# Softmax maxima of attention jobs: another order of issue in a graph and attention kernel

### Which function is being tuned?

```python
q = jnp.einsum('bnsd,neod->bneso', sx, wq)
k = jnp.einsum('bnsd,nod->bnso', sx, wk)
v = jnp.einsum('bnsd,nod->bnso', sx, wv)
scores = jnp.einsum('bnesd,bntd->bnest', q, k) * d ** 0.5 + causal
att = jax.nn.softmax(scores, axis=-1)
qkv = jnp.einsum('bnest,bntd->bnesd', att, v)
out = jnp.transpose(qkv, (0, 1, 3, 2, 4)).reshape(b, nh, s, ne * d)
gs = jax.nn.softmax(jnp.einsum('bnsf,nef->bnse', out, gate_w) + gate_b[None, :, None, :], axis=-1)
mixed = jnp.einsum('bnsed,bnse->bnsd', out.reshape(b, nh, s, ne, d), gs)
```

### What was edited?

The maxima and totals are no longer placed job by job while the list is built. After the loop, a pass from the last max unit to the first gives each a planned length of 1.6 times its cost, with the end of a job's last unit at 7.5 us before the job's first score (6.5 before); a unit that finds no room runs over into the time of the job before. A second pass, forwards, keeps each unit behind the loading of its job's queries (`loaded`) and 0.3 us behind the unit before it. A total is placed 1.6 us behind its maximum, or just ahead of the maximum after next where that comes sooner. The transposition and the DMA of the row of maxima move from 5.7, 5.1 and 4.5 us to 6.7, 6.1 and 5.5 us ahead of the first score, and the earliest begin of a job's maxima moves from 1 us behind the first score of the job before to 7.5 us ahead of it.

```diff
@@ -96,7 +96,9 @@
                         (7, "pre_norm"), (10, "pre_store")):
             at(t0 + d, name, b)
 
-    start, end, ready = {}, {}, {}
+    start, end, ready, loaded = {}, {}, {}, {}
+    SPREAD = 1.6
+    ROW = 7.5
     for f, (b, lo, hi) in enumerate(BLOCKS):
         a = gathered(T * b + hi - 1) + 10.5
         for d, name in ((-12, "row_load"), (-6, "xn_t"), (-5.6, "xn_c"), (0.3, "agg_t"), (0.8, "agg_c"), (2, "gnn"),
@@ -111,17 +113,13 @@
             for d, name in ((0, "q"), (0.5, "q_hi"), (2, "q_lo"), (3, "q_store"), (6, "qk_load")):
                 at(q + d, name, j)
             units = MAXU[max_from[j]:max_from[j + 1]]
-            begin = max(q + 10, start.get(j - 1, 0) + 1)
+            begin = max(q + 10, start.get(j - 1, 0) - ROW)
             need = sum(k * cols * 0.00125 + 0.3 for _, _, _, k, cols, _ in units)
-            start[j] = max(end.get(j - 1, 0), begin + need + 6.5)
-            room = start[j] - 6.5 - max(begin, start[j] - 6.5 - 2.5 * need)
-            for u in range(len(units)):
-                t = start[j] - 6.5 - room * (len(units) - u) / len(units)
-                at(t, "max", max_from[j] + u)
-                at(t + 1.6, "total", max_from[j] + u)
-            at(start[j] - 5.7, "row_t", j)
-            at(start[j] - 5.1, "row_c", j)
-            at(start[j] - 4.5, "row_in", j)
+            start[j] = max(end.get(j - 1, 0), begin + need + ROW)
+            loaded[j] = q + 10
+            at(start[j] - ROW + 0.8, "row_t", j)
+            at(start[j] - ROW + 1.4, "row_c", j)
+            at(start[j] - ROW + 2.0, "row_in", j)
             at(start[j] + 1, "rep_load", j)
             t = start[j]
             for g in range(group_from[j], group_from[j + 1]):
@@ -139,6 +137,20 @@
         for n in range(NH):
             at(t + 18.2 + 1.8 * n, "gt", NH * f + n)
             at(t + 19.6 + 1.8 * n, "og", NH * f + n)
+
+    latest, t = {}, end[NJ - 1]
+    for u in reversed(range(len(MAXU))):
+        j, _, _, k, n_cols, _ = MAXU[u]
+        t = min(t, start[j] - ROW) - SPREAD * (k * n_cols * 0.00125 + 0.3)
+        latest[u] = t
+    begins, t = [], 0
+    for u, (j, *_) in enumerate(MAXU):
+        t = max(t + 0.3, latest[u], loaded[j])
+        begins.append(t)
+    for u, t in enumerate(begins):
+        at(t, "max", u)
+
+        at(min([t + 1.6] + [x - 0.01 for x in begins[u + 2:u + 3]]), "total", u)
     TAIL = (("t_load", -4), ("t_yc", 0), ("t_a1", 1.2), ("t_v1", 3.5), ("t_a2", 4.1), ("t_d1", 7),
             ("t_a3", 8.5), ("t_h1", 11), ("t_a4", 11.6), ("t_d2", 13.5), ("t_h2", 15.5), ("t_a5", 16.1),
             ("t_d3", 18), ("t_zc", 20), ("t_a6", 20.6), ("t_v2", 24), ("t_a7", 24.6), ("t_d4", 27.5),
```

### What does the profiler show before the change?

One profiled execution on the slowest core, in us unless ns is written; L12 is line 12 of the kernel. 1 busy time (PEld: TensorE's weight loads), 2 busy tenths in 40 slices (PEclk: granted clock), 3 DMA queues, 4 the chain that ended last, 5 costly groups with the idle time before them and its releaser, 6 DMA issues.

```text
span 2830.9 us, 33847 instructions
## 1 busy us (share of the span) xinstructions
PE 2061.4 (73%) x10811; PEld 1035.6 (37%) x10811; DVE 1877.7 (66%) x2739; ACT 1685.7 (60%) x3928; POOL 1603.4 (57%) x1632
## 2 busy tenths in 40 slices
PE   0014758878787778878887787887788788888895
PEld 0002324434343434434343343433344343444342
DVE  6997768765878568865876657795765455544551
ACT  0003537665667548756675656785677566766683
POOL 6674577773577637754575435676467756660000
PEclk9995758876789669967798878997789787888896
DMA  4446565575366555664455554566546645553110
GB/s 98 89 101 138 112 127 123 116 133 125 83 137 128 109 116 115 142 114 124 86 130 124 106 124 91 106 138 123 100 110 122 117 111 96 110 103 98 41 36 16
DMA packets 203210, 305.80 MB, mean 108 GB/s; under 512 B 44597, under 2 KB 103417, under 8 KB 203033
## 3 DMA queue, kind: packets, MB, share of 16 engines
q0 software_dynamic: 51200, 104.96, 26.7%
q1 hardware_dynamic: 151832, 198.68, 24.9%
HBM read 239.48 MB, written 62.95 MB: 107 GB/s over the span
## 4 chain that ended last, share of the span: by engine, by line
PE 33%; DVE 23%; POOL 14%; issue 11%; ACT 10%; DMA 8%; SPq 2%; ACTq 0%; DVEq 0%; POOLq 0%
POOL fetched L518 14%; PE MX L797 7%; PE PVO L840 6%; DVE mx L1032 6%; PE G L824 5%; ACT MX L631 4%; DVE top L978 4%; DVE score L980 4%; DMA q_st<-mrow 2%; DVE fetched L990 2%; PE PVO L737 2%; ACT probs L620 2%; PE MX L804 2%; PE G L782 2%; DMA q_cols<-q_hl 1%
## 5 line engine op out<-in xcount | busy, mean ns | idle before, releaser
L518 POOL DMA_INDIRECT fetched<-table,index x1600 | 1590.6, 994 | 929.4 <-issue 478.1
L1032 DVE TENSOR_REDUCE mx<-MX 128x1 fp32r<-128x640 f32 (+6 forms) x704 | 718.0, 1025 | 597.4 <-PE MX L804 594.3
L620 ACT ACTIVATE probs<-G 128x512 f32<-128x512 f32 (+1 forms) x1216 | 679.3, 578 | 543.7 <-PE G L827 380.2
L631 ACT ACTIVATE MX<-MX,mx 128x128 f32<-128x128 f32 (+7 forms) x1024 | 735.1, 721 | 148.4 <-DVE mx L1032 142.5
L824 PE MATMUL G<-q_st,k_st 97*128 97x512 f32 (+3 forms) x1536 | 619.5, 455 | 133.4 <-DMA q_st<-mrow 48.6
L797 PE MATMUL MX<-k_st,q_st 96*128 96x512 f32 (+3 forms) x1536 | 560.9, 452 | 191.2 <-ACT MX L631 143.7
L797 PEld LDWEIGHTS MX<-k_st,q_st 96*128 96x128 f32 x1536 | 296.8, 229 | 307.4 <-ACT MX L631 204.6
L737 PE MATMUL PVO<-still 128*128 128x256 bf16 x1391 | 401.8, 289 | 0.0
L840 PE MATMUL PVO<-probs,v_sb 128*32 128x512 f32 (+3 forms) x3072 | 383.6, 576 | 19.3 <-ACT probs L620 19.2
L824 PEld LDWEIGHTS G<-q_st,k_st 97*128 97x128 f32 x1536 | 302.3, 216 | 240.4 <-DMA q_st<-mrow 61.0
L978 DVE MAX8 top<-score 128x8 f32<-128x1024 f32 x256 | 312.6, 1221 | 2.8
(11 more groups left out here) (152 smaller groups left out, 1656.8 us busy)
## 6 DMA issues: line engine op xcount, KB each, us to landing
q_st<-q_cols SPq DMA_DIRECT2D x192, 256.0 KB
adj_t<-in_adj SPq DMA_DIRECT2D x64, 512.0 KB
q_cols<-q_hl SPq DMA_DIRECT2D x64, 512.0 KB, 3.5
fetched<-table,index POOLq DMA_INDIRECT x1600
rep<-sx_cols SPq DMA_DIRECT2D x256, 64.0 KB
k_st<-sx_cols SPq DMA_DIRECT2D x192, 64.0 KB
sx_cols<-sx_hl SPq DMA_DIRECT2D x16, 512.0 KB, 4.6
xa<-in_x SPq DMA_DIRECT2D x8, 512.0 KB
```

The lines of the kernel that those rows point to most:

```text
L518: pool.indirect_dma_start(fetched[k % 2][:, r, :], None, table[k // T][:, :], bass.IndirectOffsetOnAxis(ap=index[:, k % IDX, r:r + 1], axi ...
L620: act.activation(probs[k % NP][:, 0:ne * w], gbank("score", k)[:, 0:ne * w], ACT.Exp)\
L631: last = act.activation(MX[k % 2][:, base:base + n_cols], MX[k % 2][:, base:base + n_cols], ACT.Exp, bias=mx[j % 2][:, e, t:t + 1].bitcast ...
L1032: dve.tensor_reduce(mx[j % 2][:, e0:e0 + ne, t], src, AX.X, ALU.max, negate=True).then_inc(mx_dve, 1)
```

### How fast was the old version?

| what | before |
|---|---|
| median of 3 runs | 2831.84 us |
| the profiled execution's own time | 2833.02 us |
| its span in the trace | 2830.9 us |
| mean granted TensorE clock | 0.818 |
| TensorE (PE) busy | 2061.4 us, 73% |
| VectorE (DVE) busy | 1877.7 us, 66% |
| ScalarE (ACT) busy | 1685.7 us, 60% |
| GpSimd (POOL) busy | 1603.4 us, 57% |

### What was expected?

It took three engines with in-order queues side by side as the bound, TensorE the fullest, its idle time winnable. 2832 - 23 - 28 + 20 = 2801 us, stated as 2803, with 2760 to 2856 us for 8 in 10.

### Faster or slower?

The kernel now needs 1.4% more time.

The changed kernel took 2873.1 us (median of 4 runs, 2866.89 to 2874.6) beside 2833.61 us for the kernel before: a ratio of 1.0141, 95% interval 1.011 to 1.0172. It is 1.4% slower, some 40 us.

What follows compares the result with a forecast made beforehand.

Steps and rivals of the forecast that it cites:

- The row of maxima, 48.6 us of waits: At a job's first score, TensorE's waits for the row's DMA: sending it one planned microsecond sooner takes off 23 us.
- An even pace: At TensorE's waits for totals that free a maxima bank: pacing maxima by their size gives back 28 of 143.7 us.
- The waits for loads (k_st) stay: At TensorE's waits for k_st: these 46.2 us come from loading and do not change.
- 10 us for maxima bunched behind their loads: At the change from short to long jobs, several maxima bunch because their queries must load first: 10 us charged.
- 10 us for what returns as waits on VectorE and ScalarE: On VectorE and ScalarE, part of the saving returns as waits: 10 us charged.
- The strongest way to the other side: Bunched maxima block TensorE's queue; waits for totals grow 57 us, row returns 23: 2866 us; slower by over 0.5%: 0.22.

### Why was the prediction wrong?

The prediction was 2803 us, faster, and the kernel took 2873.1 us. The changed kernel has three parts: the row of maxima is sent one planned microsecond sooner; a job's maxima may begin 7.5 us ahead of the first score of the job before, not 1 us behind it (the early begin); and they are spaced by 1.6 times their cost (the pace), not in equal steps. **The main cause of the outcome: the change lets the maxima of a job reach TensorE's in-order queue before the job's queries and keys have been loaded, and everything behind them stands still; TensorE's waits for loads rose from 46.2 to 124.3 us, while the earlier row gave back 40.6 us and the waits for totals gave nothing.** That leaves 39.8 us, and 40 us were measured; all of TensorE's idle time together grew by 34.0 us, so that the agreement is this close is in part luck.

The strongest test is a crossing. With the loads planned 5 us earlier and the maxima left where the change put them, the waits at the short jobs fell from 61.1 to 1.6 us and the kernel took 0.9782 of the time of the kernel before. The same earlier loads in the old order gave 0.9876. So where the loads are late, the new order is 1.4% slower than the old; where they are early, it is about 1% faster (0.9782 / 0.9876 = 0.990; with the two intervals taken as independent, 0.982 to 0.998). This shows that the loss hangs on when the queries are made, stored and loaded, which the edit moves together. It does not show that the time came back as waits alone: of the 87.3 us between the spans of the changed kernel with and without the earlier loads, 29.9 us are less idle time of TensorE and 57.4 us are matmuls that ran faster, the same number of them, at a granted clock of 0.830 in place of 0.806. That the standstills hold the clock down would fit, but no run tested it.

Point by point:

- *The row of maxima, 48.6 us of waits, of which about half would come back.* The mechanism was right and the term too small: 40.6 us came back. But that holds only beside the early begin. The row's microsecond alone on the old kernel brought 20.8 us, made the waits for totals 39.1 us longer and cost 1.0%.
- *An even pace gives back a fifth of the 143.7 us of waits for totals.* It gave back nothing: 146.0 us. The wider room could: with the early begin alone, and a job's maxima at equal steps, these waits were 107.5 us. Spacing them by 1.6 times their cost did not collect that: with the equal steps put back beside the other two parts these waits were 111.7 us, though the waits for loads grew by 23.4 us and the kernel was still 1.0% slower than before. Why the pace forfeits it was not settled; spreading the nine bunched maxima of the first long job changed nothing (ratio 1.0139).
- *The waits for loads (k_st) stay; 10 us for maxima bunched behind their loads.* **This is the step that failed: 10 us were charged, and the waits for loads grew by 78.1.** It took the plan's guard, "not before the queries are loaded", for the real thing. The guard is a planned 10 us from the making of the queries to their use; in the case followed in the trace 23.4 us lay between. And it looked for trouble only at the change from short to long jobs. There the waits grew by 17.4 us; 61.1 us came at the third and fourth short jobs, whose queries are planned 2 us behind the start of the job two places ahead, and whose first maximum the change moved from about 15 planned us behind their making to the 10 of the guard.
- *10 us for what returns as waits on VectorE and ScalarE.* VectorE's idle time ahead of the maxima rose from 597.4 to 659.0 us, but it is the same standstill seen from the engine behind: where TensorE waited 7.47 us for a load, VectorE showed 9.45 and ScalarE 9.21 us.
- *The strongest way to the other side, 2866 us by waits for totals that grow by 40%.* The number came near, the mechanism did not happen.

What the runs do not allow is to put the loss on one of the change's three parts. With any one of them undone the kernel was still slower than before: by 5.2% without the early begin, by 2.0% without the row's microsecond, by 1.0% without the pace. The early begin alone brought as many waits for loads (120.2 us) and lost nothing (ratio 0.9978), because it saved 71.5 us of the other two waits. So the loss is what the parts together leave: waits for loads paid in full, with no gain in totals against them. Nor does the sum of the three waits hold where the changed kernel has its loads early: +34.6 us by the sum, 62 us less measured. There the gain over the kernel before is in TensorE's busy time, 50.1 us less, with an idle time 4.1 us longer. Of the 105.3 us of waits for loads that are left, 81.6 are at the first long jobs, which need the block's last gather; that TensorE merely reaches these jobs sooner fits, but was only argued.

The Trainium skill, in "Perfetto Trace Analysis", section "Identifying the Most-Contended Engine", says that matmul busy time is not a good measure of how near a kernel is to its limit. No run here measures that distance; what the two traces show is that TensorE's busy share, 73% before and 72% after, told nothing of the 40 us, while the list of what its idle time waited for did.

### What carries over to other kernels?

In a schedule that only fixes the order in in-order queues, a guard such as "10 us after the queries are planned to be made" protects nothing unless the trace bears out the 10: measure from producer to landing before moving a consumer forward, and move the producer with it. When one wait is taken away, list all waits of the fullest engine again, and set its whole idle time and its busy time beside them: here three lines of that list came to 39.8 us of the 40, but the same three said +34.6 us for the order with earlier loads, which was 62 us faster, with TensorE's busy time 50.1 us shorter. And test the parts of a schedule change beside each other, because they do not add up: the same pace cost 0.4% beside the row and the early begin (1.0141 / 1.01, within the noise), 2.2% beside the early begin alone (1.0195 / 0.9978) and 4.1% beside the row alone (1.0518 / 1.0101).

### What was not expected of the hardware?

The granted TensorE clock does not rank these kernels: 0.818 before, 0.806 after, 0.830 with the changed kernel's loads earlier, but 0.824 with the row's microsecond taken back, which was no faster than the changed kernel (ratios 1.0195 and 1.0141). Yet it can be the larger part of a gain: between the changed kernel and the same with its loads earlier, 57.4 of 87.3 us. And the loads of a job take long to land: in the wait followed in the timeline the last of six load DMAs had been issued by 2261.04, and the matmul that they release began 8.9 us later; from 2262 to 2270 us the DMA engines were busy for 0.94 of the time. Whether the gathers, which run beside them, are the reason was not tested.
